# A two-layer kernel: the second Fourier transform on folded data, and a later wait and a half transposition in the delta layer

**Trace summary.** How to read it: one execution, slowest core, us unless ns; L and a number is a source line. 1 busy time by engine, 2 the same in 40 slices (tenths; PEclk the granted TensorE clock), 3 DMA queues, 4 the chain that set the end, 5 groups by cost and what they waited for, 6 DMA issues and landing times. The chain is left out here.

```text
span 2609.3 us, 27093 instructions
## 1 busy us (share of the span) xinstructions
PE 2066.4 (79%) x8841; PEld 1229.2 (47%) x8841; DVE 1894.4 (73%) x1882; ACT 1157.1 (44%) x1989; POOL 1069.0 (41%) x680
## 2 busy tenths in 40 slices
PE   3602959989899898998989988114899899898996
PEld 2301814334343343433434333013777777787785
DVE  5720047997979979799797988377767877876865
ACT  2001454665555565555655554143334444443432
POOL 0054026666657566575665766101022122122120
PEclk7855979999999999999989999656999999999998
DMA  7001333233233333332332322440000000000000
GB/s 274 1 22 53 110 108 136 103 108 145 108 114 119 105 131 106 114 134 90 132 133 98 123 91 105 105 132 20 5 21 1 20 19 1 20 9 11 16 7 11
DMA packets 110229, 206.17 MB, mean 79 GB/s; under 512 B 10488, under 2 KB 87475, under 8 KB 93152
## 3 DMA queue, kind: packets, MB, share of 16 engines
q1 hardware_dynamic: 104288, 195.90, 21.3%
q0 software_dynamic: 5888, 9.61, 1.9%
HBM read 181.72 MB, written 27.26 MB: 80 GB/s over the span
## 5 line engine op out<-in xcount | busy, mean ns | idle before, releaser
L400 POOL TENSOR_TENSOR m_h<-m_h,m_crow 128x1024 f32<-128x1024 f32 x256 | 596.1, 2350 | 426.3 <-DVE m_h L707 248.7
L714 DVE TENSOR_TENSOR_SCAN m_h<-m_dA,m_h 128x1024 f32<-128x1024 f32 x256 | 571.9, 2276 | 162.5 <-ACT m_dA L498 159.2
L644 PE MATMUL m_psY<-m_h,mc_ident 128*128 128x512 f32 x768 | 364.6, 612 | 34.3 <-DVE m_h L720 29.9
L498 ACT ACTIVATE m_dA<-m_delta,m_negA 128x510 f32<-128x510 f32 x512 | 325.2, 678 | 109.6 <-DVE m_h L714 108.8
L707 DVE TENSOR_TENSOR m_h<-m_brow,m_dx 128x2048 f32<-128x2048 f32 x128 | 336.8, 2631 | 3.7 <-PE m_psY L644 3.3
L613 PE MATMUL m_psF<-m_G,mc_wf 128*128 128x512 f32 x640 | 300.6, 617 | 16.2 <-ACT m_Z L509 16.2
L644 PEld LDWEIGHTS m_psY<-m_h,mc_ident 128*128 128x128 f32 x768 | 147.8, 194 | 226.7 <-issue 181.2
L1522 PE MATMUL a_bank<-a_XT,a_M 128*128 128x128 f32 (+1 forms) x1536 | 198.2, 272 | 35.2 <-DVE a_XT L1859 34.5
L613 PEld LDWEIGHTS m_psF<-m_G,mc_wf 128*128 128x128 f32 x640 | 122.3, 196 | 192.3 <-issue 162.9
L1522 PEld LDWEIGHTS a_bank<-a_XT,a_M 128*128 128x128 f32 (+1 forms) x1536 | 172.5, 182 | 54.8 <-DVE a_XT L1859 50.7
L1522 PE MATMUL a_bank<-a_QT,a_X 128*128 128x128 f32 (+1 forms) x1536 | 175.6, 267 | 0.0
(11 more groups left out here) (317 smaller groups left out, 3343.1 us busy)
## 6 DMA issues: line engine op xcount, KB each, us to landing
m_brow<-bc_scratch SPq DMA_DIRECT2D x64, 1024.0 KB, 5.0
m_crow<-bc_scratch SPq DMA_DIRECT2D x64, 1024.0 KB, 4.7
cr_convw<-in_convw SPq DMA_DIRECT2D x1, 5120.0 KB, 23.1
e_w<-in_w SPq DMA_DIRECT2D x16, 256.0 KB, 2.9
slots_scratch<-r_zeros SPq DMA_DIRECT2D x1, 2560.0 KB, 9.3
e_xs<-slots_scratch SPq DMA_DIRECT2D x8, 320.0 KB, 5.0
rows_scratch<-e_ys POOLq DMA_DIRECT2D x8, 320.0 KB, 4.8
xrows<-in_x SPq DMA_DIRECT2D x4, 512.0 KB, 5.3
```

Of the source, the lines that this page charges most:

```text
L400: pool.tensor_tensor(hs, hs, crow[:, g % 2, 2 * k:2 * k + 2, :], ALU.mult).then_inc(hc_done, 1)
L498: ins = act.activation(dA[:, e % 2, n, :, 1:], dr, ACT.Exp, scale=negA[:, r, k:k + 1])
L644: mm = pe.matmul(psY[:, c, :], lhsT=ident[:], rhs=turned(h[:, un % NB, n, :]), start=False, stop=un >= 14 and n == last - 1)
L714: dve.tensor_tensor_scan(hq, dA[:, k].rearrange("p n s l -> p (n s l)"), hq, 0.0, ALU.mult, ALU.add).then_inc(scan_done, 1)
```

**Timings so far.**

| what | value |
|---|---|
| time, median of 3 runs | 2617.36 us (2616.86 to 2619.84) |
| profiled execution: own time, span | 2611.02 us, 2609.3 us |
| mean granted TensorE clock | 0.899 of full speed |
| busy over the span: PE, DVE, ACT, POOL | 79%, 73%, 44%, 41% |
| scan stage, 1000 to 1300 us: PE, DVE, ACT, POOL busy | 276.27, 256.41, 176.27, 192.17 us of 300 |
| the same stretch: granted clock | 0.95 |
| delta layer, 2200 to 2400 us: PE, DVE, ACT, POOL busy | 181.47, 149.40, 80.65, 42.83 us of 200 |
| the same stretch: granted clock | 0.97 |
| scan stage: four starts of the large Silu (L513), one each turn | first at 771.4, last at 1251.5 us, so 160.0 us a turn |
| delta layer: S-products' evictions, six (two a turn) | first at 2152.0, last at 2350.4 us, so about 99 us a turn |

**Computes.**

```python
# layer 0, Fourier branch (x is the first half of the input projection, [B, 256 channels, 256 tokens])
xf = jnp.fft.fftn(x, axes=(-2, -1))
xc = jnp.concatenate([xf.real, xf.imag], axis=1)
xc = lax.conv_general_dilated(xc, fft_conv_w, (1,), [(2, 2)], ...)       # 5 taps, 512 channels
xc = jax.nn.silu(xc + fft_conv_b[None, :, None])
re, im = jnp.split(xc, 2, axis=1)
x_out = jnp.fft.ifftn(lax.complex(re, im), axes=(-2, -1))
v = jnp.abs(x_out * z_out)                                               # only the modulus is used
# layer 1, the delta rule, token by token
def step(S, inp):
    q_t, k_t, v_t, b_t = inp
    delta = (v_t - jnp.einsum('bhk,bhkv->bhv', k_t, S)) * b_t[..., None]
    S = S + jnp.einsum('bhk,bhv->bhkv', k_t, delta)
    return (S, jnp.einsum('bhk,bhkv->bhv', q_t, S))
```

**Modification.** In the scan stage the second transform is split by symmetry. DVE forms `ZF`: for each pair of frequencies k and 256-k their sum and their difference, with the two unpaired frequencies copied (one negated) into place. It does so once a turn, after the scans of unit 8. `S3` reads `ZF` in place of `Z` and waits for it. In `S4` each half of the frequencies then contributes to 256 columns with one table (cosines for the sums, sines for the differences), so that its 16 matmuls a turn have 256 columns each in place of 512. `FFT_STEPS` is laid out anew, with the same total of 76, and no step in unit 8. The semaphore after the fourth eviction of the convolution is another one.

In the delta layer PE waits for `S` ahead of `M`'s transpositions, no longer ahead of the Gram products. At the last level only the first 64 columns of `XT` are transposed, into 64 rows, and ACT copies one contiguous 64-row, 32-column piece of each head in place of alternate blocks of 32 columns.

```diff
+        self.odd = sb("odd", [P, 2, L])
-    FFT_STEPS = [2, 2, 6, 7, 7, 6, 7, 7, 4, 4, 4, 4, 4, 4, 4, 4]
+    FFT_STEPS = [4, 3, 7, 7, 7, 6, 6, 4, 0, 4, 4, 4, 4, 6, 6, 4]
...
                         if k == 3:
-                            ins.then_inc(conv_out, 1)
-                            act.wait_ge(conv_out, i + 1)
+                            link(ins)
                             ins = act.activation(Z[:], Z[:], ACT.Silu)
...
+                                if j == S3:
+                                    pe.wait_ge(folded, i + 1)
+                            if j < S4:
+                                mm = pe.matmul(psF[:], lhsT=lhsT, rhs=rhs, start=n == 0, stop=n == len(mms) - 1)
+                            else:
+                                mm = pe.matmul(psF[:, n // 2 * 256:n // 2 * 256 + 256], lhsT=lhsT, rhs=rhs, start=n % 2 == 0, stop=n % 2 == 1)
...
-                        yield from stage(S4 + k, [(U[:, kc, s, a * 256 + dc * P:a * 256 + (dc + 1) * P], dft_s[:, a, kc, :])
-                                                  for a in range(2) for kc in range(2)])
+                        part = lambda kc, a: U[:, kc, s, a * 256 + dc * P:a * 256 + (dc + 1) * P]
+                        even = dft_s[:, 0, 0, 0:256]
+                        yield from stage(S4 + k, [(part(0, 0), even), (part(1, 1), odd_s[:, 1, :]), (part(0, 1), even), (part(1, 0), odd_s[:, 0, :])])
...
+                def fold(i):
+
+                    dve.wait_ge(fft_evicted, i * FJOBS + S3)
+                    low, high = Z[:, :, :, 1:128], Z[:, :, :, 129:256][:, :, :, ::-1]
+                    dve.tensor_tensor(ZF[:, :, :, 1:128], low, high, ALU.add)
+                    dve.tensor_tensor(ZF[:, :, :, 129:256], low, high, ALU.subtract)
+                    dve.tensor_copy(ZF[:, :, :, 0:1], Z[:, :, :, 0:1])
+                    dve.tensor_copy(ZF[:, 0:2, :, 128:129], Z[:, 2:4, :, 128:129])
+                    dve.tensor_scalar(ZF[:, 2:4, :, 128:129], Z[:, 0:2, :, 128:129], -1.0, None, ALU.mult).then_inc(folded, 1)
...
                         scan(i, s, 1)
+                        if s == FOLD:
+                            fold(i)
...
                         wait("o_out", at(i, ck, 0))
-                        wait("s_out", i * 2 + 2 * ck)
                         for s in range(2):
                             n = 2 * s + ck
                             mm(bank[:, A[s], :], fm[:, n, 2, :], flat(bd[:, ck, s, 1])).then_inc(s_["gram_ready"], 1)
...
                             mm(bank[:, 4 + s, :], fm[:, n, 1, :], flat(bd[:, ck, s, 0])).then_inc(s_["gram_ready"], 1)
+                        wait("s_out", i * 2 + 2 * ck)
                         for s in range(2):
                             wait("m_out", at(i, ck, s) + 1)
...
-                                    ins = pe.transpose(bank[:, C[s], hd * P:(hd + 1) * P], XT[:, s, hd, :], ident[:])
+                                    if l < NL - 1:
+                                        ins = pe.transpose(bank[:, C[s], hd * P:(hd + 1) * P], XT[:, s, hd, :], ident[:])
+                                    else:
+                                        ins = pe.transpose(bank[0:H, C[s], hd * P:(hd + 1) * P], XT[:, s, hd, 0:H], ident[:])
...
-                                copy(cols_h(X[:, s], 1 << (k - 1), 0), cols_h(h4(C[s]), 1 << (k - 1), 0)).then_inc(s_["q_out"], 1)
+                                if k < NL:
+                                    copy(cols_h(X[:, s], 1 << (k - 1), 0), cols_h(h4(C[s]), 1 << (k - 1), 0)).then_inc(s_["q_out"], 1)
+                                else:
+                                    copy(X[0:H, s, :, 0:H // 2], h4(C[s])[0:H, :, 0:H // 2]).then_inc(s_["q_out"], 1)
```

More of the change, by code:

```diff
@@ L154 @@
 class MambaConstants:
-    LOADS = 7
+    LOADS = 8
     FOLD_LOADS = 3
@@ L176, in load @@
         for dst, name in ((self.winT, "winT"), (self.small, "small"), (self.xp, "xpT"), (self.dtT, "dtT"), (self.wout, "woutT"),
-                          (self.ident, "ident")):
+                          (self.ident, "ident"), (self.odd, "odd")):
             sp.dma_start(dst[:], t[name]).then_inc(self.loaded, 16)
@@ L208, in mamba_fft @@
         winT_s, dft_s, wf_s, wk, xp_s, dtT_s, wout_s = consts.winT, consts.dft, consts.wf, consts.wk, consts.xp, consts.dtT, consts.wout
-        small_s, ident = consts.small, consts.ident
+        small_s, ident, odd_s = consts.small, consts.ident, consts.odd
         negA = sb("negA", [P, 2, 32])
@@ L219, in mamba_fft @@
         U = sb("U", [P, 2, 2, 512])
-        Z = sb("Z", [P, 4, 2, L])
+        Z, ZF = sb("Z", [P, 4, 2, L]), sb("ZF", [P, 4, 2, L])
         V, V2 = sb("V", [P, 4, L]), sb("V2", [P, 4, L])
@@ L244, in mamba_fft @@
         job_ready, job_evicted = sem("job_ready"), sem("job_evicted")
-        fft_ready, fft_evicted, conv_out, z_taken = sem("fft_ready"), sem("fft_evicted"), sem("conv_out"), sem("z_taken")
+        fft_ready, fft_evicted, z_taken = sem("fft_ready"), sem("fft_evicted"), sem("z_taken")
+        folded = sem("folded")
         index_ready, gathered, moe_step, moe_stored = sem("index_ready"), sem("gathered"), sem("moe_step"), sem("moe_stored")
@@ L281, in mamba_fft @@
         assert max(ends.values()) <= UNITS
-        PARTS1, PARTS0, MAXZ = 5, 14, 9
+        PARTS1, PARTS0, MAXZ, FOLD = 5, 14, 9, 8
         END_ACT, END_DVE = (2.05, 3.05), (1, 2, 3)
@@ L612, in stage @@
                                     pe.wait_ge(xntok_loaded, i * 16 + 16)
-                            mm = pe.matmul(psF[:], lhsT=lhsT, rhs=rhs, start=n == 0, stop=n == len(mms) - 1)
+                                if j == S3:
[4 more added lines that the diff above has]
+                                mm = pe.matmul(psF[:, n // 2 * 256:n // 2 * 256 + 256], lhsT=lhsT, rhs=rhs, start=n % 2 == 0, stop=n % 2 == 1)
                         mm.then_inc(fft_ready, 1)
@@ L622, in fft @@
                         s, kc = k // 2, k % 2
-                        yield from stage(S3 + k, [(Z[:, m, s, kc * P:(kc + 1) * P], dft_s[:, m // 2, m % 2, :]) for m in range(4)])
+                        yield from stage(S3 + k, [(ZF[:, m, s, kc * P:(kc + 1) * P], dft_s[:, m // 2, m % 2, :]) for m in range(4)])
                     for k in range(4):
                         s, dc = k // 2, k % 2
-                        yield from stage(S4 + k, [(U[:, kc, s, a * 256 + dc * P:a * 256 + (dc + 1) * P], dft_s[:, a, kc, :])
-                                                  for a in range(2) for kc in range(2)])
+                        part = lambda kc, a: U[:, kc, s, a * 256 + dc * P:a * 256 + (dc + 1) * P]
+                        even = dft_s[:, 0, 0, 0:256]
+                        yield from stage(S4 + k, [(part(0, 0), even), (part(1, 1), odd_s[:, 1, :]), (part(0, 1), even), (part(1, 0), odd_s[:, 0, :])])
                 def total(i, un):
@@ L2088, in shape_constants @@
     dft = np.stack([chunks(np.concatenate(t, 1)) for t in ([c, s], [-s, c])], 1)
+    odd = np.where(k[:P, None] == 0, (-1.0) ** k[None, :], s[:P])
     i, j = np.arange(P)[:, None], np.arange(P)[None, :]
@@ L2097, in shape_constants @@
         "ident": np.eye(P),
+        "odd": np.stack([odd, -odd], 1),
         "iota8": np.arange(NE),
```

**Outcome.** The kernel now needs 2.2% less time.

The kernel with the change took 2560.06 us (median of 4 runs, 2557.55 to 2562.55), against 2617.70 us for the kernel before, measured again beside it (4 runs). The ratio is 0.9779, with a 95% interval of 0.9762 to 0.9796: about 58 us less.

A forecast was written before the change was run, and what follows sets the result against it. PE was taken to bound the scan stage; 40 us there, 22 us from the delta layer's moved wait and 2 us from the half transposition made 64 us off 2617, about 2553 us, range 2530 to 2590.

The forecast's parts named there:

- The wait's 3.6 us go, and 2.8 us of them are kept: Delta layer, PE's wait for S between chunks: up to 3.5 us a turn, about 2.8 kept, 22 us over 8 turns.
- The half transposition brings 1 to 3 us: Delta layer's level chains: one ACT copy of each chain shortens by some 0.1 us, 1 to 3 us in all.
- TensorE bounds the scan stage, so 5 us of its 7 us a turn are kept, 40 us in all: Scan stage: halving columns of 32 PE instructions saves about 7 us a turn; 5 us taken, 40 us over 8 turns.
- The fold's 3.2 us of VectorE work fit into its idle time, but not wholly: Scan stage: five new DVE operations, about 3.2 us a turn, partly fit idle time, as DVE is busy 137 of 160.
- With fewer steps in unit 7 the wait of 8.21 us shrinks: Scan stage, unit 7: fewer convolution steps should shrink DVE's idle 8.21 us before the next scan; no separate size given.

**Why the prediction was right about the total and wrong about its parts.**

**The main cause of the gain is the moved wait in the delta layer.** With TensorE's wait for the state S moved behind the Gram products, and nothing else changed, the kernel took 2564.3 us against 2617.3 us (37 to 59 us less by the interval), with everything 2560.1 us. A turn of the delta layer fell from 98.7 to 92.7 us, with eight turns in the kernel. The gain has two parts of like size. TensorE had stood idle for 3.6 us a turn for S, which the Gram products do not read (26.9 us over the eight turns). And the products behind that gap took 6.25 us in place of 3.70 us (20.4 us over the eight turns), as the granted clock was 0.59 there, mostly the lower level of 1.2 GHz, and 1.00 without the gap. Filling the gap with redundant matmuls, the wait left where it was, gave 2.64 us a turn back (2591.6 us against 2617.3 us), which shows the second part by itself.

The Trainium skill's page "TensorE: Matmul & The Clock Gate", in the section "What's actually happening", says that the array's default is the throttled 1.2 GHz and that activity releases it. This case's trace agrees: the same eight instructions took 3.70 us at a granted clock of 1.00 behind a gap of 0.37 us, and 6.25 us at 0.59 behind one of 3.58 us.

Point by point:

- **"The wait's 3.6 us go, and 2.8 us of them are kept": right in mechanism, mis-sized.** The step that failed is that the Gram products' 6.25 us were taken as their price. The first chunk's identical products took 3.70 us in seven of the eight turns of the same trace, and the prediction does not compare them. The term had 2.8 us a turn, 22 us in all; it measured 6.0 us a turn. Nearly all of the idle time was kept, and about 2.5 us of clock came with it.
- **"The half transposition brings 1 to 3 us": not shown.** Alone it gave a ratio of 1.0009 (0.9982 to 1.0036), too wide to tell 2 us. One ACT copy of each pair went from 0.39 to 0.27 us, but on top of the moved wait the turn did not become shorter.
- **"TensorE bounds the scan stage, so 5 us of its 7 us a turn are kept, 40 us in all": wrong; this is the step that failed most.** The stage returned 1.35 us a turn between the two traces, and the scan part alone had a ratio of 0.9989 (0.9966 to 1.0013), at most 9 us. The saving on TensorE was real: its busy time fell from 146.5 to 140.2 us a turn. Only 4.5 us of that is in the 32 narrowed instructions, which went from 0.45 to 0.31 us each and not to the half; the rest is spread over other groups, part of it by the clock. That TensorE's time counts in this stage is borne out: in two traces of the unchanged stage it was busy for 1025.7 us over seven turns at a granted clock of 0.95 and for 1015.7 us at 0.96, and the turns took 1120.4 and 1112.3 us. What failed is that VectorE's idle time, 21 us a turn, was read as a debt of TensorE alone, to be paid back with nothing new on VectorE. VectorE was busy for 138.2 us of the 160. Its idle time did fall, by 5.7 us a turn, but its work rose by 4.4 us: 2.9 us for the fold, and 1.9 us in additions that now ran beside products of GpSimd and took up to 3.63 us in place of 1.20 us. The prediction put the second of these at nothing.
- **"The fold's 3.2 us of VectorE work fit into its idle time, but not wholly": size right, its effect too small.** The five operations take 2.9 us. Without them a turn took 156.7 us in place of 158.7 us, and the kernel 2542.5 us in place of 2560.1 us. So about 2 us of each turn's saving paid for the fold. With it left out, TensorE's saving still brought only 3.35 us a turn against the kernel before. There VectorE's other work had grown by 2.8 us, and new waits for the sum and for a square root had appeared; how the rest divides between them was not tested.
- **"With fewer steps in unit 7 the wait of 8.21 us shrinks": right.** With the old layout of the Fourier steps and all else changed, VectorE waited up to 8.8 us for the Silu there and the kernel took 2574.2 us, 14 us more; its scan turn of 161.4 us was longer than that of the kernel before. Without the new layout the fold would have made the stage slower.

The total, 2553 us against 2560 us, came near by luck: some 31 us too many in the scan stage met some 22 us too few in the delta layer.

What stays open is the size of the scan stage's gain, within 0 to 9 us. The turn of the unchanged stage took 160.06 us in two profiled executions and 158.9 us in two others. Its length goes with the granted clock: in one trace 159.3 us at 0.96 and 161.5 us at 0.95. Why the clock differs between executions was not tried.

**What to carry to other kernels.**

Before a slow stretch is taken at its price, compare it with the same instructions elsewhere in the trace and read the granted clock beside it: a gap on TensorE may cost its own length and then, as here, most of that again in the work behind it (3.58 us and 2.55 us). Place a wait at the first instruction that needs what it waits for, or that overwrites what the other still reads. An engine's idle time that comes from another's lateness is no free room for new work, where both are near 90% busy (2.9 us of new work cost 2.0 us of the turn): work moved from one to the other trades one wait for another, and instructions that did not change can grow longer once they run beside others. So look at both busy time and waits of each engine by whole turns, and ask what an engine that comes earlier will run beside.

**What the hardware showed that was not expected.**

- Redundant matmuls made the kernel faster: four more in each turn, inside a wait, took it from 2617.3 to 2591.6 us (ratio 0.9895 to 0.9946), by the granted clock that stayed at 1.00.
- The same addition of 128x1024 elements on VectorE took 1.20 to 1.23 us in all 16 cases of the kernel before. In the kernel after, the seven that overlap a product of GpSimd took 1.29 to 3.63 us, five of them three times as long, and the nine others 1.20 to 1.23 us. The overlap as the cause was not tested.
- A wait of TensorE shorter than 3.58 us also brought the clock down: behind the last turn's wait of 2.45 us for the state S the granted clock was 0.69, and the eight products took 5.37 us.
